# The last expert stage: all squares on ScalarE, and the shared down products moved in between the up products

**Trace summary.** How to read it: one execution, slowest core, us unless ns; L and a number is a source line. 1 busy time by engine, 2 the same in 40 slices (tenths; PEclk the granted TensorE clock), 3 DMA queues, 4 the chain that set the end, 5 groups by cost and what they waited for, 6 DMA issues and landing times. The chain is left out here.

```text
span 352.1 us, 4509 instructions; the slowest of 8 cores (340.6 to 352.1 us)
## 1 busy us (share of the span) xinstructions
PE 317.7 (90%) x1451; PEld 132.0 (37%) x1451; DVE 238.7 (68%) x536; ACT 240.0 (68%) x308; POOL 128.4 (36%) x124
## 2 busy tenths in 40 slices
PE   6696599996999999998899999999997999799696
PEld 2352022321232232231122333323443997454285
DVE  3874758764476666778867878893678377775833
ACT  2650989994799999989999998894776004404510
POOL 0143556664445665433443434332443011001400
PEclk9885589999699999999999999999999899989979
DMA  6575778853000010010000000000000000000000
GB/s 128 144 164 147 179 197 289 226 135 85 26 32 21 10 32 31 0 32 30 1 32 30 26 5 31 27 6 0 0 2 0 0 3 0 0 2 1 0 2 30
DMA packets 17785, 18.50 MB, mean 53 GB/s; under 512 B 2401, under 2 KB 14178, under 8 KB 17762
## 3 DMA queue, kind: packets, MB, share of 16 engines
q1 hardware_dynamic: 17762, 18.21, 19.1%
HBM read 13.23 MB, written 4.98 MB: 52 GB/s over the span
## 5 line engine op out<-in xcount | busy, mean ns | idle before, releaser
L680 POOL TENSOR_TENSOR r_m<-r_m,r_l 128x512 f32<-128x512 f32 x64 | 81.6, 1276 | 106.0 <-ACT r_l L820 106.0
L820 ACT ACTIVATE r_l<-r_l 128x1536 f32<-128x1536 f32 (+2 forms) x65 | 94.5, 1456 | 0.0
L843 DVE COPY r_m<-ps_second 128x512 f32<-128x512 f32 x64 | 44.3, 691 | 44.5 <-PE ps_second L707 40.2
L739 PE MATMUL ps_g<-r_m,kv 128*64 128x512 f32 x256 | 70.7, 631 | 0.0
L739 PE MATMUL ps_g<-r_l,kv 128*64 128x512 f32 x256 | 70.6, 630 | 0.0
L805 ACT ACTIVATE r_l<-ps_l 128x1024 f32<-128x1024 f32 x64 | 64.6, 1009 | 2.0 <-PE ps_l L707 2.0
L811 ACT ACTIVATE r_l<-r_l 128x512 f32<-128x512 f32 x64 | 40.3, 629 | 25.1 <-DVE r_l L851 24.9
L882 DVE TENSOR_TENSOR r_m<-r_l,ps_first 128x512 f32<-128x512 f32 x64 | 43.7, 683 | 5.9 <-ACT r_l L820 5.8
L851 DVE TENSOR_TENSOR r_l<-r_m,ps_first 128x512 f32<-128x512 f32 x64 | 44.0, 687 | 2.2
L707 PE MATMUL ps_first<-qk_st 64*128 64x512 bf16 x64 | 25.5, 399 | 13.0 <-DVE r_m L882 5.5
L1215 POOL TENSOR_TENSOR b_r<-b_r 128x512 f32<-128x512 f32 x15 | 15.8, 1051 | 52.1 <-ACT b_r L1203 52.1
(11 more groups left out here) (167 smaller groups left out, 328.7 us busy)
## 6 DMA issues: line engine op xcount, KB each, us to landing
rq_rep<-rq_scr SPq DMA_DIRECT2D x16, 256.0 KB, 3.1
qk_st<-qk_scr SPq DMA_DIRECT2D x3, 512.0 KB, 8.2
qk_scr<-parts SPq DMA_DIRECT2D x2, 672.0 KB, 4.4
qk_st<-qk_scr SPq DMA_DIRECT2D x1, 1024.0 KB, 7.8
qk_st<-qk_scr SPq DMA_DIRECT2D x6, 128.0 KB, 2.5
qk_st<-qk_scr SPq DMA_DIRECT2D x3, 256.0 KB, 3.9
qk_scr<-parts SPq DMA_DIRECT2D x2, 384.0 KB, 9.6
qk_scr<-parts SPq DMA_DIRECT2D x3, 224.0 KB, 5.7
```

The costliest lines, as they stand in the source:

```text
L680: nc.gpsimd.tensor_tensor(r, r, product[:, k % L_SLOTS, :], ALU.mult).then_inc(first_inverted, 1)
L739: last = nc.tensor.matmul(ps_g[a * KV:(a + 1) * KV, n % 2, :], kv[:, hp, a, j, :], r[:, a, :], start=j == 0, stop=j == SEQ_TILES - 1)
L820: nc.scalar.activation(r, r, ACT.Exp, scale=-1.0).then_inc(inverted, 1)
L843: nc.vector.tensor_copy(r_m[:, k % M_SLOTS, 0, :], ps_second[:]).then_inc(second_copied, 1)
```

**Old kernel.**

| what | value |
|---|---|
| time, median of 3 runs | 348.89 us (347.29 to 349.61) |
| span of the profiled execution, slowest core (core 3) | 352.1 us |
| spans of the eight cores in it | 340.6 to 352.1 us |
| busy share of the span: TensorE, VectorE, ScalarE, GpSimd | 90%, 68%, 68%, 36% |
| GpSimd squares in the whole program | 15, mean 1051 ns |
| last stage of core 3, first gate product to last sum | 320.73 to 349.28 us |
| core 3, 322.0 to 330.4 us: TensorE busy, granted clock | 8.35 of 8.4 us, 1.00 |

**Computes.**

```python
def relu2(x):
    return jnp.square(jax.nn.relu(x))
...
topk_idx, topk_w = _router(x2, gate_w, bias_e)      # 4 of 16 experts, out of 2 of 4 groups
combine = zeros((T, 16)).at[rows, topk_idx].add(topk_w)
def body(acc, inp):
    wu, wd, cw = inp
    y = relu2(x2 @ wu.T) @ wd.T                     # 64 inner columns for each expert
    return (acc + cw[:, None] * y, None)
routed, _ = scan(body, zeros_like(x2), (up_w, down_w, combine.T))
shared = relu2(x2 @ shared_up.T) @ shared_down.T    # 256 inner columns
out = routed + shared
x = x + out
```

**Change tried.** In the last block ScalarE squares every chunk after its relu, and GpSimd squares none. TensorE does the down product of the first shared chunk after up product 4 and that of the second after up product 6. The weights are turned, and their copy on ScalarE is made, ahead of chunk 8 instead of chunk 9. Blocks 0 and 1 keep the division of squares; the wait counts are rewritten for it.

```diff
+LAST_FREE, LAST_WEIGHTS_COPY = (4, 6), 8
...
-    def by_pool(i):
+    def by_pool(n, i):
-        return i % 2 == 0
+        return n < BLOCKS and i % 2 == 0
...
     def wait_squared(self, eng, n, i):
-        mine = self.by_pool(i)
-        in_block = len([k for k in range(CHUNKS) if self.by_pool(k) == mine])
-        before = len([k for k in range(i + 1) if self.by_pool(k) == mine])
-        eng.wait_ge(self.pool_squared if mine else self.act_squared, in_block * n + before)
+        mine = self.by_pool(n, i)
+        before = len([k for m in range(n) for k in range(CHUNKS) if self.by_pool(m, k) == mine])
+        in_block = len([k for k in range(i + 1) if self.by_pool(n, k) == mine])
+        eng.wait_ge(self.pool_squared if mine else self.act_squared, before + in_block)
...
             for i in range(CHUNKS):
-                if i == CHUNKS - 1:
+                if i == LAST_WEIGHTS_COPY:
                     f.copy_weights(act, 2)
                 f.relu(act, 2, i)
...
-            for i in range(CHUNKS):
-                f.square(pool, 2, i)
...
             for i in range(CHUNKS):
-                if i == CHUNKS - 1:
+                if i == LAST_WEIGHTS_COPY:
                     f.turn_weights(pe, 2)
                 f.into_u(pe, 2, i)
+                if i in LAST_FREE:
+                    f.into_y(pe, 2, LAST_FREE.index(i))
             for c in range(W_LAG):
-                f.into_y(pe, 2, c)
                 f.weights_on_rows(pe, 2, c)
-            for i in range(W_LAG, f.FREE):
-                f.into_y(pe, 2, i)
             for c in range(ROUTED):
                 f.into_y(pe, 2, f.FREE + c)
                 if c + W_LAG < ROUTED:
                     f.weights_on_rows(pe, 2, c + W_LAG)
```

More of the change, by code:

```diff
@@ L1203, in relu @@
         self.nc.scalar.activation(r, self.ps_u[:, k % self.SLOTS, :], ACT.Relu).then_inc(self.relu_ready, 1)
-        if not self.by_pool(i):
+        if not self.by_pool(n, i):
             act.wait_ge(self.relu_ready, k + 1)
@@ L1210, in square @@
     def square(self, pool, n, i):
-        if self.by_pool(i):
+        if self.by_pool(n, i):
             pool.wait_ge(self.relu_ready, CHUNKS * n + i + 1)
```

**After the run.** Change in run time: -1.3%.

The changed kernel is faster by 1.35%: the ratio of its time to the time before is 0.9865 with a 95% interval of 0.9828 to 0.9903, out of 20 runs of each. On the median of 348.89 us measured before the change that is 344.2 us (0.9865 x 348.89), with 342.9 to 345.5 us as its interval. The ratio rests on the fast runs alone, 7 of the changed kernel's 20, while the plain medians of all 20 runs, 347.52 us against 350.01 us, lie only 2.49 us apart. So the direction is sure, and the size in the time of the slowest core less so than the interval says.

The account below looks back on a forecast made before the run. The last expert stage was taken as bound first by VectorE's routing chain, then by TensorE's down products. Shortening the chain, less ScalarE's pace, with part of it clock, summed to 3.7 to 5 us, likeliest 4.6: 344.3 us, range 342.0 to 346.6.

Parts of the forecast that it names:

- The stretched chain: VectorE's routing in the last expert stage: five small steps beside GpSimd's squares lengthened by about 3.4 us together; done near 330.0, not 333.4.
- What ScalarE pays: Last block on ScalarE: relu with its square takes 1.16 us start to start, so the eighth relu starts near 331, then 331.4.
- first routed down product: TensorE, after the first weight broadcast and VectorE's 0.69 us product: starts near 334.9 instead of 339.95, 5 us on this core.
- The clock: TensorE after the gap, at half speed until 339.5: a core whose clock returns sooner loses about 1.4 us less, gaining some 3.7.
- The sum's bounds: Whole last expert stage: a gain of 3.7 to 5 us, likeliest 4.6, with the rest of the stage keeping its length.
- The rival that did not come: Up products paced by ScalarE let the clock fall to 0.50 early, products double, about 352 us; slower by over 1%: 0.03.

**Why the prediction came out right, and where it missed.**

The stage is timed on each core from the start of the gate exponentials to the start of the last sum, in one profiled execution of each kernel. The turn is TensorE's transposition of the gate weights. "The gap filled" is the kernel before with twelve products on TensorE that nothing reads, put where TensorE waits for the routing.

The forecast was 344.3 us with a range of 342.0 to 346.6 and faster by over 1% as the likeliest outcome; the ratio puts the time at 344.2 us (342.9 to 345.5). That the two agree to 0.1 us is in part luck: the plain medians lie 2.49 us apart, the mean of the core spans fell by 3.3 us and the mean stage by 4.02, against a forecast of 4.6.

**Main cause.** GpSimd's squares had been holding up VectorE's chain of small routing steps, and TensorE waited 3.07 us for that chain's result on every core (3.06 to 3.07). With the squares on ScalarE and nothing else changed, the routing was done 8.05 us after the gate exponentials instead of 11.5, and the stage took 21.96 us instead of a mean of 25.21, which is 3.25 of the 4.02 us that the whole change takes off the mean core. That GpSimd's activity itself is the cause was shown by giving it five products of 128x512 on data that nothing reads: the routing went back to 11.1 to 12.1 us and the stage to a mean of 24.52, and to 23.28 at the least, on cores whose clock did not fall.

**The stretched chain.** The prediction said that five small steps were lengthened by 3.4 us together. The routing ended 3.42 us earlier (11.47 to 8.05), and the step on 16 elements went from 1.01 to 0.18 us. Right in mechanism and size. The Trainium skill, SBUF — State Buffer, "Who interferes with whom", states that VectorE in a two-port mode, or with two inputs in SBUF against a GpSimd instruction that reads SBUF, shares a port pair with GpSimd exclusively: the one that starts first holds it for its whole instruction and the other is blocked, and a reduction never contends on trn2. The traces agree: beside GpSimd's work a scan with two inputs took 1.15 us instead of 0.28 and a tensor_scalar 0.86 instead of 0.18, ending 0.15 and 0.04 us after the GpSimd product beside it, while a reduction that ran wholly within a GpSimd product took 0.25 us, as it does with GpSimd idle. Which mode a tensor_scalar ran in, no row shows.

**What ScalarE pays.** The prediction put relu and square at 1.16 us from start to start and let that pace, and no longer the routing, hold TensorE. Measured are 1.15 us, and in the changed kernel the turn starts 1.08 us after its weights are there. With the squares alone moved, ScalarE's pace does set the stage: its copy of the turned weights starts 11.30 us after the exponentials, though the weights were ready at 8.05. This is why 3.42 us of chain are worth only 1.77 us where the clock is full both times: 23.73 us with the gap filled, 21.96 with the squares moved. In the changed kernel the two down products between the up products fill that time, and around the turn the chain that ended last runs on TensorE. The turn was forecast 9.4 us after the exponentials and came at 9.13; the first routed down product was forecast at 13.0 and came at 12.28.

**The down products between the up products.** Alone, with the squares still on GpSimd, the new order took the stage to a mean of 23.97 us, 1.24 less than before, since a wait of 2.02 us for the routing stayed; on cores at full clock it was 0.60 us less (23.13 against 23.73). The kernel's time shows no difference (ratio 0.9994, 0.9951 to 1.0038), but that interval cannot exclude 1.24 us. On top of the moved squares the order adds 0.77 us.

**The clock.** The prediction booked 1.4 us, the difference between a core whose clock came back late and one whose clock came back sooner (stages of 26.66 and 25.27 us). It did not price the fall itself, which cost 2.93 us on the profiled core (26.66 against 23.73 with the gap filled). Filling the gap, which removed only that fall, took the stage from a mean of 25.21 to 23.73 us; that these 1.48 us resemble the 1.4 is chance, as they are another quantity. The mean gain splits at this order into 1.48 us of clock, 1.77 us of squares and 0.77 us of order, together 4.02.

**What was off.** The sum's bounds. It gave 3.7 to 5 us from two cores. All eight gained 2.53 to 5.47 us: two cores had lost nothing to the clock across the same gap (stage 23.7 us, clock at 1.00 throughout), so they had nothing to win back there, and the forecast had not counted that case. The upper bound fell short because the profiled core's first routed down product came 0.7 us earlier than forecast, less 0.27 us by which the tail grew; 0.25 of the 0.7 us was there at the turn (9.37 forecast, 9.12 on the core traced), the rest came behind it, in the last two up products, the weight spread and VectorE's product. The likeliest 4.6 us stands beside 4.7 us from the ratio (1.35% of 348.89) and 4.02 us of stage on the mean core; the ratio's interval, 3.4 to 6.0 us, cannot tell these apart. The mean of the core spans, 3.3 us less with a standard error of 0.3, speaks for the lower of them.

**The rival that did not come.** The slower way was a clock falling early, with TensorE paced by ScalarE. The granted clock of the changed kernel was 1.00 throughout the stage on every core, and all eight stages agree within 0.01 us.

**What to carry to other kernels.**

Before giving GpSimd an elementwise product because it is idle, look at what VectorE does at that time: a chain of dependent steps of 0.2 us each loses up to a whole GpSimd instruction (1.04 us) where one of its steps is held up, which shows as a tiny step of up to 1.15 us that ends within 0.15 us of GpSimd's row. When the chain is what TensorE waits for, moving the product to an engine with slack pays even if that engine becomes the new pace; then put independent matmuls into the holes which the new pace leaves. Where cores reach a stage at different times, time the stage on each core: it resolved 0.01 us here, while the kernel's ratio had an interval of 0.4% to either side.

**What the runs showed of the hardware.**

- The same gap does not cost the same on every core. After a wait of 2.02 us with nothing on TensorE, four cores stayed at 1.00 and had the short stage, and four fell (0.54 to 0.60 in the 1.5 us from the turn) and had the long one; after 3.07 us two kept the clock and six did not. With five GpSimd products on unread data added to the changed kernel, none of three cores fell after 1.89 us, and three of five after 2.86 us. A core that fell took 3.61 us for two up products, against 1.94. With no gap, or one filled with idle products, all eight cores agreed within 0.02 us. A gap of this size thus adds spread as well as time to a program whose slowest core counts.
- The same VectorE step beside the same GpSimd product is held up on one core and not on another. In the kernel with the five added products, routing ended at 11.13 us on three cores and at 12.10 on five. On a core of the first group GpSimd's first product lasted 1.11 us and two VectorE steps ran beside it before a third took 0.66 us; on one of the second it lasted 1.04 us and the step that began 0.03 us after it took 1.06 us. First core 0, then core 3, core 1 and core 5, the same place each time:

```profile
319.41 1.11 POOL L1577 TENSOR_TENSOR b_r<-b_zb 128x512 f32<-128x512 f32 x1 [30.38 <-ACT b_r L1206]
319.43 0.18 DVE L1097 TENSOR_TENSOR f_sums<-f_biased 128x16 f32<-128x16 f32 x1
319.65 0.25 DVE L1099 TENSOR_REDUCE f_group<-f_sums 128x16 f32<-128x96 f32 x1
...
319.94 0.66 DVE L1104 TENSOR_TENSOR f_g_more<-f_group 128x64 bf16<-128x64 f32 x1
```

Core 3:

```profile
313.78 1.04 POOL L1577 TENSOR_TENSOR b_r<-b_zb 128x512 f32<-128x512 f32 x1 [30.39 <-ACT b_r L1206]
313.81 1.06 DVE L1097 TENSOR_TENSOR f_sums<-f_biased 128x16 f32<-128x16 f32 x1
```

Core 1:

```profile
314.44 1.04 POOL L1577 TENSOR_TENSOR b_r<-b_zb 128x512 f32<-128x512 f32 x1 [30.39 <-ACT b_r L1206]
314.46 1.06 DVE L1097 TENSOR_TENSOR f_sums<-f_biased 128x16 f32<-128x16 f32 x1
```

Core 5:

```profile
316.80 1.11 POOL L1577 TENSOR_TENSOR b_r<-b_zb 128x512 f32<-128x512 f32 x1 [30.41 <-ACT b_r L1206]
316.83 0.18 DVE L1097 TENSOR_TENSOR f_sums<-f_biased 128x16 f32<-128x16 f32 x1
```

The offset in the rows does not tell which way it goes: the step ran through in 0.18 us at 0.02 us on core 0 and at 0.03 on core 5, and was held at 0.03 on core 3 and at 0.02 on core 1. What goes with it is the length of GpSimd's product, 1.11 us where the step ran through and 1.04 where it was held, on all eight cores of each of the four kernels in which GpSimd works in this stage (12 of 32 ran through). So whichever is let in first makes the other wait; what settles that stays open. In the kernel before, both cases ended at the same 11.46 to 11.48 us.

- Not every small VectorE step is held up. In the same kernel the four MAX8 took 0.41 us together within a GpSimd product, as they do with GpSimd idle, and in the kernel before a reciprocal on 4 elements took 0.18 us, again the same.
